# First stage of an eight-core MetaFormer kernel: order of the first slices, spread of the loads, fewer idle-time matmuls

## The chip, the cores and the metric

The kernel runs on all 8 cores of one Trainium2 chip. Each of the four videos of eight frames goes to a pair of cores: both read all eight frames, each owns four of them and computes their output, and the cores exchange nothing. The metric is the device time of one execution in microseconds, that of the slowest core; a lower time is better.

## The reference

Two layers on `x` of 32 x 56 x 56 x 96 (four videos of eight frames). The first stage of the kernel is the head of layer 0, the channel norm and the input projections:

```python
x = x + conv0(_ln_c(x), ...)          # layer 0
#   xs  = x @ w_f  + b_f    -> q, ctx, gates      (own frames)
#   xt  = x @ w_ft + b_ft   -> ctx_t, gates_t     (all eight frames of the video)
#   two levels of depthwise conv + gelu in space (3x3, 5x5) and in time (3, 5),
#   gated sums and means, out = q * mod * mod_t, projection
t = t + ffn0(_ln_t(t))                # fp8 products, fp16 sums, relu between
x = x + conv1(_ln_c(x), ...)          # 5x5 depthwise, gate = conv*alpha + bias
t = t + ffn1(_ln_t(t))
```

## The kernel before

An image is cut into 28 slices (`R = 28`) of two image lines, 112 positions (`POS`). The kernel has stages A (norm and projections, slice by slice), B (the convolutions, 48 pairs of channels), C (modulation, projection and the first FFN), G (the second layer's 5x5 convolution) and the second FFN. Here stage A and its exit into B matter. Every engine runs its own list of instructions in order; the lists are written as turns, in which turn k does one step of slice k, another of slice k+3 and so on. Engines wait for one another on semaphores.

In stage A slice n goes this way. SP loads `a_x` (`load_x`, 336 KB, six buffers) and, for odd n, the transposed copy `a_xc` (`load_xc`, 336 KB, four buffers); for even n TensorE transposes `a_x` (`tr_a`) and ScalarE copies it to `a_xc` (`xc_a`, in two halves). VectorE takes the statistics (`bn_a`, L307), ScalarE the square root of the variance (`sd_a`, L316). The root of each position is sent by a small DMA from ScalarE's queue into the 97th partition of `a_xc` (`sd_row`, L842, the row DMA below), where it multiplies the bias in the projection. GpSimd copies the own frames into `a_xT` (`xT_a`, L1292), which needs the row DMA. TensorE computes `s_ctx` (L586), `q` (L578) and `t_ctx` (L596) from it. ScalarE evicts the first (`s_out`, L854) and q (`q_out`, L848), VectorE the third (`t_out`, L1060, after `rstd_t`, L1055). SP stores q to memory (`store_q`, L398); q has two buffers, so `q_out(n)` waits for the store of slice n-2.

SP's list sets the order of all loads: slices 0 and 1 with constants and weights, then slices 2 and 3 after a wait for the row DMA of slice 0 (L462), `load_xc(3)` and slice 4 after the row DMA of slice 1 (L466), slice 5 after that of slice 2 (L470), then the two loads of the FFN weights (`p_ffn`, L473). After that its turn k loads slice k+6, stores q of slice k-1 and, at given turns, issues one of: lane rows, taps (`load_tmix`), strip copies from memory to memory (`copy_piece`), and the band weights of stage B (`load_w0`, `load_w1`, turns 14 to 21). Stage B cuts the edges of these bands on GpSimd (L344).

TensorE does some matmuls whose result nobody reads (`keep_warm`, L543): 4 after the first transposes, 4 after the weights are centred, and 16 at the end of the stage (`WARM_B`), ahead of the wait of `after_A` and the gate matmuls L615 and L616. Stage B's first convolution `s1(0)` (L638) comes after them in TensorE's list and needs ScalarE's L888. The FFN weights are transposed on TensorE in turns 4 and 7 (L571, L572) and cast on ScalarE in turns 5 and 8; the biases are cast on VectorE in turn 10.

Of the kernel before, what the change touches and what calls it, by code (L numbers as in the profile page):

```python
# [43 lines left out]
FFN_COLS = HB * C + HID + C + HB  # L44
# [24 lines left out]
def metaformer(nc, x, x_cols, strips, frame_taps, lanes, weights, ffn_weights_in, constants, out):  # L69
# [60 lines left out]
    p_ffn = place("p_ffn", [128, 2, FFN_COLS], F32)  # L130
# [54 lines left out]
    with ExitStack() as ctx:  # L185
# [6 lines left out]
        A_TR, A_Q, A_S, A_T, A_W = (0, 1), 2, 3, (4, 5), (6, 7)  # L192
# [6 lines left out]
        f_bank = lambda l, n: 5 * (n % 2) if l else 0  # L199

        G_CONV, G_PROD = (0, 1, 2, 3), (4, 5)
        WARM_A, WARM_B, WARM_TAIL, WARM_MEANS, WARM_ROWS, WARM_TR, WARM_G = 4, 16, 4, 6, 4, 5, 20

        t_cols = lambda bank, lo=0, hi=TP: ps[lo:hi, bank, 0:2 * NT].rearrange("p (g k) -> p g k", g=2)
        s_cols = lambda bank: ps[0:POS, bank, 0:2 * NS].rearrange("p (g s) -> p g s", g=2)
# [147 lines left out]
            return engine.tensor_tensor(g_x[:, i % BANDS], xn1[:, :, 4 * i:4 * i + 4].rearrange("p s g -> p g s"),  # L353
                                        d_mr[:].unsqueeze(1).to_broadcast([POS, 4, NS]), ALU.subtract)

        BANDS_FROM = 14
        T_PART = ((0, 4), (4, TT))

        def turns(count, lead, tail, turn):
# [20 lines left out]
        def _(sp):  # L380
# [19 lines left out]
            def copy_piece(kind, j):  # L400

                pitch, line = PITCH[kind], LINE[kind]
                lo, hi = (4 * PIECE * j * pitch + 2 * POS if j else POS), 4 * PIECE * (j + 1) * pitch + 2 * POS
                rows = COPIES // 2 if kind == 0 else COPIES
                for r in range(COPIES // rows):
                    first = copies[kind].offset + rows * r * line + lo
                    dst = bass.AP(tensor=copies[kind].tensor, offset=first, ap=[[line, rows], [1, hi - lo]])
                    src = bass.AP(tensor=strips.tensor, offset=strips.offset + kind * max(LINE) + lo - POS + POS * r, ap=[[0, rows], [1, hi - lo]])
                    sp.dma_start(dst, src).then_inc(s_copied[kind][j], 16)
# [49 lines left out]
            load_x(1)  # L459
            load_xc(1)  # L460

            sp.wait_ge(a_xc_in[0], 16)  # L462
            load_x(2)
            load_x(3)

# [3 lines left out]

            sp.wait_ge(a_xc_in[2], 16)  # L470
            load_x(5)
            for l in range(2):
                sp.dma_start(p_ffn[:, l], ffn_weights_in[l][:, 0:FFN_COLS]).then_inc(s_load_f, 16)  # L473

            def load_tmix(h):

                rows = slice(TP // 2 * h, TP // 2 * h + TP // 2)
                sp.dma_start(tmix[rows].rearrange("p c i t -> p (c i t)"), frame_taps[rows]).then_inc(s_tmix_in, 16)

            def turn(k, a):  # L480
                a(load_x, k + XBUF)
                a(store_q, k - 1)
                if k > 0:
                    a(load_xc, k - 1 + CBUF)
                if k == 2:
                    with nc.allow_non_contiguous_dma(reason="two numbers to a partition, once"):
                        sp.dma_start(gate_in[:], ffn_weights_in[0][:, FFN_COLS:]).then_inc(s_gate_in, 16)
                if k == 4:
                    sp.dma_start(lane_rows[:].rearrange("p t j -> p (t j)"), lanes).then_inc(s_tmix_in, 16)
                if k in (5, 7):  # L490
                    load_tmix(k // 2 - 2)
                if k in (9, 11):
                    copy_piece(k // 2 - 4, 0)
                if k == BANDS_FROM:

                    sp.wait_ge(s_quant, 4)
                    sp.wait_ge(s_bq, 4)
                if k in (BANDS_FROM, BANDS_FROM + 3, BANDS_FROM + 6):
                    load_w0((k - BANDS_FROM) // 3)
                if k in (BANDS_FROM + 1, BANDS_FROM + 4, BANDS_FROM + 7):  # L500
                    load_w1((k - BANDS_FROM) // 3)
            turns(R, 0, 1, turn)

            for q in range(BANDS, QUADS):
# [31 lines left out]
        def _(pe):  # L536
# [63 lines left out]
            def turn(k, a):  # L600
                if k >= 0:
                    a(tr_a, k + 1, 0)
                a(s_ctx, k)
                a(q, k)
                if k >= 0:
                    a(tr_a, k + 1, 1)
                a(t_ctx, k, 0)
                a(t_ctx, k, 1)
                if k in (4, 7):
                    ffn_weights((k - 1) // 3 - 1)  # L610
            turns(R, 1, 0, turn)
            pe.wait_ge(s_quant, 4)
            keep_warm(A_W[1], WARM_B)
# [196 lines left out]
        def _(act):  # L810
# [46 lines left out]
            def turn(k, a):  # L857
                if k >= 0:
                    a(xc_a, k + 1, 0)
                if k <= 0:  # L860
                    a(s_out, k)
                a(sd_a, k + 3)
                if k > 0:
                    a(s_out, k)
                a(sd_row, k + 3)
                if k == -3:
                    xc_a(0, 0)
                    xc_a(0, 1)
                a(q_out, k)
                if k >= 0:  # L870
                    a(xc_a, k + 1, 1)
                if k in (5, 8):
                    ffn_weights((k - 2) // 3 - 1)
            turns(R, 3, 0, turn)

            nc.scalar.activation(table_warm[:, 1:2], ones[:], ACT.Gelu)
# [150 lines left out]
        def _(dve):  # L1027
# [47 lines left out]

            def turn(k, a):
                a(rstd_t, k - 1, 0)
                if k > 2:
                    a(bn_a, k + 4)
                a(t_out, k - 1, 0)  # L1080
                a(rstd_t, k - 1, 1)
                a(rstd_a, k + 2)
                a(t_out, k - 1, 1)
                if k <= 2:
                    a(bn_a, k + 4)
                if k == -3:
                    centre_weights()
                if k == 10:
                    ffn_biases()
            turns(R, 3, 1, turn)  # L1090
            after_A(dve)
# [393 lines left out]
```

## Time and profile before

| what | value |
|---|---|
| runs | 648.57, 648.63, 650.47 us; median 648.63 |
| profiled execution | 647.26 us |
| its cores' spans | 638.4 to 645.3 us (core 7) |
| stage A on core 7 | to about 123 us |
| TensorE busy on the page's core | 581.7 us (90%) |
| VectorE busy | 524.6 us (82%) |
| ScalarE busy | 459.4 us (71%) |
| GpSimd busy | 318.4 us (49%) |

The spans run from a core's first to its last instruction; the execution's time has some 2 us more around the longest. The profile has a page for one core and a trace of all cores that can be asked for a timeline, for waits, and for the busy time of each engine in a stretch. In a timeline a line gives the start and the length of a group of like instructions, the engine (a name that ends in q is the engine's queue, which issues DMAs), the line of the kernel, the operation, output and input, and the count; in brackets stands how long the engine had been idle and what ended that. The granted clock of TensorE is given as a share of 2.4 GHz.

### The profile page before, as it was taken

The page shows a single profiled execution, that of the slowest core. Times are in us where ns is not written, and L with a number is a line of the kernel's source. Part 1 is how long each engine was busy: PE and PEld are TensorE (multiplying, and loading weights), DVE is VectorE, ACT ScalarE, POOL GpSimd, SP SyncE. Part 2 cuts the span into 40 slices and gives each one's busy share as a digit, 9 for nine tenths or more (in the row PEclk, how much of TensorE's full clock was granted, in tenths as well). Part 3 has the DMA queues.
Part 4 walks back from the last instruction along what each step waited for, and adds up shares of the span by engine and source line. Part 5 has one row for each costly group of instructions (what it writes and reads, how often), then busy time and mean ns, then how long its engine had stood idle before and what let it go on. Part 6 is the DMA issues. An engine that isn't in the chain of part 4 may idle for free. (4 is left out here: it accounts for less than half of the span.)

```text
span 643.7 us, 14838 instructions; the slowest of 8 cores (638.4 to 645.3 us)
## 1 busy us (share of the span) xinstructions
PE 581.7 (90%) x4940; PEld 494.1 (77%) x4940; DVE 524.6 (82%) x1462; ACT 459.4 (71%) x962; POOL 318.4 (49%) x408
## 2 busy tenths in 40 slices
PE   5899999999999999999999999999679996777865
PEld 5688888898888888888878887787469995344543
DVE  3466665459999999999978999999975657999996
ACT  2476657688888888888638888888733222888896
POOL 1132322345555555555524788887874663022245
PEclk9699999999999999999999999999969998575575
DMA  4899997237755455444028422222007991021223
GB/s 136 222 232 257 232 278 199 87 90 181 182 161 160 128 163 160 130 129 117 2 66 223 117 77 66 76 77 66 12 1 197 243 249 33 1 53 47 55 55 97
DMA packets 42265, 81.41 MB, mean 126 GB/s; under 512 B 20202, under 2 KB 28970, under 8 KB 41998
## 3 DMA queue, kind: packets, MB, share of 16 engines
q1 hardware_dynamic: 38606, 80.36, 46.6%
q8 instruction: 40, 0.66, 0.5%
q10 hardware_dynamic: 3584, 0.10, 0.4%
q14 instruction: 35, 0.29, 0.2%
HBM read 70.71 MB, written 15.23 MB: 134 GB/s over the span
## 5 line engine op out<-in xcount | busy, mean ns | idle before, releaser
L1365 POOL TENSOR_TENSOR spat<-spat,f_y 112x384 f32<-112x384 f32 (+1 forms) x58 | 61.2, 1056 | 92.0 <-DVE f_y L1214 92.0
L1315 POOL TENSOR_TENSOR p1t<-g1t,tgate 64x392 f32<-64x392 f32 x48 | 48.6, 1012 | 87.0 <-DVE acct L1139 80.1
L730 PEld LDWEIGHTS ps<-w2q,f_h 128*128 128x128 fp8e5 x672 | 43.2, 117 | 51.9 <-issue 32.1
L730 PE MATMUL ps<-w2q,f_h 128*128 128x96 fp8e5 x672 | 50.3, 240 | 22.8 <-ACT f_y L974 20.3
L1292 POOL COPY a_xT<-a_xc 97x448 f32<-97x448 f32 x28 | 27.8, 996 | 85.5 <-DMA a_xc<-st_rstd 43.5
L316 ACT ACTIVATE st_rstd<-stats,cols 112x4 f32<-112x4 f32 (+2 forms) x115 | 34.2, 298 | 46.9 <-DVE stats L307 46.6
L655 PE MATMUL ps<-g1s,b_w 112*112 112x108 f32 (+1 forms) x576 | 64.4, 261 | 0.3 <-DVE spat L1128 0.3
L655 PEld LDWEIGHTS ps<-g1s,b_w 112*112 112x112 f32 x576 | 63.6, 178 | 0.6 <-issue 0.6
L960 ACT ACTIVATE f_h<-ps 128x1344 f16<-128x1344 f32 (+1 forms) x49 | 60.9, 1243 | 0.1
L721 PE MATMUL ps<-f_xT,w1q 96*128 96x448 fp8e5 (+1 forms) x174 | 55.4, 439 | 4.6 <-ACT f_xT L952 2.4
L655 PE MATMUL ps<-g_x,g_w 112*112 112x108 f32 (+1 forms) x576 | 58.1, 263 | 1.2 <-issue 1.1
L655 PEld LDWEIGHTS ps<-g_x,g_w 112*112 112x112 f32 x576 | 57.2, 178 | 2.1 <-issue 1.8
L1190 DVE TENSOR_SCALAR f_h<-f_h,b1q 128x448 f16<-128x448 f16 (+1 forms) x147 | 54.9, 426 | 0.9 <-ACT f_h L960 0.7
L307 DVE BATCH_NORM_STATS2 stats<-spat 112x6 f32<-112x192 f32 x168 | 52.1, 350 | 2.9 <-POOL spat L1365 2.8
L596 PEld LDWEIGHTS ps<-w_all,a_xc 97*128 97x128 f32 x392 | 48.8, 198 | 7.4 <-issue 5.9
L596 PE MATMUL ps<-w_all,a_xc 97*128 97x128 f32 x392 | 50.3, 281 | 0.5 <-DVE second L1060 0.5
L1145 DVE TENSOR_TENSOR second<-acct,ps 64x196 f32<-64x196 f32 x96 | 49.6, 516 | 0.7
L1010 ACT ACTIVATE ps<-ps,cols,gate_in 112x448 f32<-112x448 f32 x24 | 16.8, 700 | 45.4 <-PE ps L655 45.4
L1321 POOL TENSOR_TENSOR p2t<-g2t,tgate 64x392 f32<-64x392 f32 x48 | 48.6, 1013 | 0.0
L1098 DVE TENSOR_TENSOR b_wt<-tmix,lane_rows 128x512 f32<-128x512 f32 x48 | 33.7, 705 | 15.7 <-PE ps L647 15.5
L893 ACT ACTIVATE b_tx<-second 128x392 f32<-128x392 f32 x48 | 44.5, 928 | 0.0
L307 DVE BATCH_NORM_STATS2 stats<-a_x 112x6 f32<-112x192 f32 x112 | 31.9, 347 | 14.9 <-DMA a_x<-in_x 14.9
(126 smaller groups left out, 1610.9 us busy)
## 6 DMA issues: line engine op xcount, KB each, us to landing
b_w<-strip_copies SPq DMA_DIRECT2D x24, 593.2 KB, 5.2
g_w<-strip_copies SPq DMA_DIRECT2D x24, 593.2 KB, 7.5
b_w<-strip_copies SPq DMA_DIRECT2D x24, 397.2 KB, 5.8
a_x<-in_x SPq DMA_DIRECT2D x28, 336.0 KB, 6.6
a_xc<-in_x_cols SPq DMA_DIRECT2D x14, 336.0 KB, 5.5
q_scratch<-a_q SPq DMA_DIRECT2D x28, 168.0 KB, 5.3
c_q<-q_scratch SPq DMA_DIRECT2D x28, 168.0 KB, 2.3
c_x<-in_x SPq DMA_DIRECT2D x28, 168.0 KB, 2.3
```

Of the source, the lines that this page charges most:

```text
L307: op = nc.vector.bn_stats(stats[:, s.slot + n % s.depth, i, :], src[:, 2 * i:2 * i + 2, :].rearrange("p t c -> p c t"))
L596: mm = nc.tensor.matmul(ps[:, A_T[h], TP * (b - lo):TP * (b - lo + 1)], a_xc[:, n % CBUF, TPOS * b:TPOS * b + TPOS, :].rearrange("c j t -> ...
L655: mm = nc.tensor.matmul(o[:, lo:hi], w[:, POS * (1 - off):POS * (2 - off)], rhs[:, lo + off * OWN:hi + off * OWN], start=(i == 0), stop=(i ...
L721: mm = nc.tensor.matmul(ps[:, f_bank(l, n) + m, 0:POS * frames(n)], w1q[l][:, 128 * m:128 * m + 128], f_xT[:, n % DEPTH, 0:POS * frames(n) ...
L730: mm = nc.tensor.matmul(ps[:, F_Y, C * j:C * j + C], f_h8[:, n % 2, HALF * m + POS * j:HALF * m + POS * j + 128], w2q[l][:, m, :], start=( ...
L893: nc.scalar.activation(b_tx[:, p % 2], t_block_cols(p, TP), ACT.Copy).then_inc(b_tx_in, 1)
L960: nc.scalar.activation(h16_slot(l, n), ps[:, f_bank(l, n):f_bank(l, n) + HB, 0:POS * frames(n)], ACT.Copy).then_inc(sF[l].h16, 1)
L1145: op = nc.vector.tensor_tensor(temp[0:OWNP, :, 2 * p + g], acct[0:OWNP, p % 2, g], ps[OWNP * g:OWNP * g + OWNP, B_TM[p % 3], 0:NT], ALU.add)
L1190: op = nc.vector.tensor_scalar(h16_slot(l, n)[:, m, :], h16_slot(l, n)[:, m, :], b1q[l][:, m:m + 1], 0.0, ALU.add, ALU.max)
L1315: nc.gpsimd.tensor_tensor(p1t[0:OWNP, p % 2], g1t[0:OWNP, p % 2], both(tgate[0:OWNP, 0]), ALU.mult).then_inc(b_p1t, 1)
L1321: nc.gpsimd.tensor_tensor(p2t[0:OWNP, p % 2], g2t[0:OWNP, p % 2], both(tgate[0:OWNP, 1]), ALU.mult).then_inc(b_p2t, 1)
L1365: nc.gpsimd.tensor_tensor(x_unit(n), x_unit(n), f_y[:, n % DEPTH, 0:frames(n)], ALU.add).then_inc(sF[l].out, 1)
```

## The change

It has five pieces, all in stage A.

- SP issues slices 2 and 3 once the square root of slice 0 is computed (`nA.sd`), instead of once its row DMA has landed.
- In the first turns VectorE takes the statistics of slice k+3 at the end of turn k (before: k+4), so that the evictions of slice k-1 and the centring of the weights stand ahead of them; slices 6 and 7 are both taken in turn 3, and later turns are as before. ScalarE evicts `s_out(k)` ahead of `sd_a(k+3)` for turns up to 3 (before: up to 0).
- The loads of the FFN weights move from the start to turns 4 and 6, the taps from 5 and 7 to 8 and 10, the strip copies from 9 and 11 to 11 and 13, the band loads from turns 14, 15, 17, 18, 20, 21 to 15, 17, 20, 22, 25, 27.
- The transposes, casts and biases of the FFN weights follow: turns 8 and 11, 9 and 12, and 13.
- `WARM_B` goes from 16 to 4; four idle-time matmuls are added at the end of turn 0.

```diff
-        WARM_A, WARM_B, ... = 4, 16, ...
+        WARM_A, WARM_B, ... = 4, 4, ...
-        BANDS_FROM = 14
+        BANDS_FROM = 15
...
-            sp.wait_ge(a_xc_in[0], 16)
+            sp.wait_ge(nA.sd, 1)
             load_x(2)
             load_x(3)
...
             load_x(5)
-            for l in range(2):
-                sp.dma_start(p_ffn[:, l], ffn_weights_in[l][:, 0:FFN_COLS]).then_inc(s_load_f, 16)
...
-                if k in (5, 7):
-                    load_tmix(k // 2 - 2)
-                if k in (9, 11):
-                    copy_piece(k // 2 - 4, 0)
+                if k in (4, 6):
+                    sp.dma_start(p_ffn[:, k // 2 - 2], ffn_weights_in[k // 2 - 2][:, 0:FFN_COLS]).then_inc(s_load_f, 16)
+                if k in (8, 10):
+                    load_tmix(k // 2 - 4)
+                if k in (11, 13):
+                    copy_piece((k - 11) // 2, 0)
                 if k == BANDS_FROM:
                     sp.wait_ge(s_quant, 4)
                     sp.wait_ge(s_bq, 4)
-                if k in (BANDS_FROM, BANDS_FROM + 3, BANDS_FROM + 6):
-                    load_w0((k - BANDS_FROM) // 3)
-                if k in (BANDS_FROM + 1, BANDS_FROM + 4, BANDS_FROM + 7):
-                    load_w1((k - BANDS_FROM) // 3)
+                if k in (BANDS_FROM, BANDS_FROM + 5, BANDS_FROM + 10):
+                    load_w0((k - BANDS_FROM) // 5)
+                if k in (BANDS_FROM + 2, BANDS_FROM + 7, BANDS_FROM + 12):
+                    load_w1((k - BANDS_FROM) // 5)
...
 # TensorE, turn k
                 a(t_ctx, k, 1)
-                if k in (4, 7):
-                    ffn_weights((k - 1) // 3 - 1)
+                if k == 0:
+                    keep_warm(A_W[1], WARM_A)
+                if k in (8, 11):
+                    ffn_weights((k - 8) // 3)
...
 # ScalarE, turn k
-                if k <= 0:
+                if k < 4:
                     a(s_out, k)
                 a(sd_a, k + 3)
-                if k > 0:
+                if k >= 4:
                     a(s_out, k)
...
-                if k in (5, 8):
-                    ffn_weights((k - 2) // 3 - 1)
+                if k in (9, 12):
+                    ffn_weights((k - 9) // 3)
...
 # VectorE, turn k
                 a(rstd_t, k - 1, 0)
+                if k == 3:
+                    a(bn_a, k + 3)
                 if k > 2:
                     a(bn_a, k + 4)
                 a(t_out, k - 1, 0)
                 a(rstd_t, k - 1, 1)
                 a(rstd_a, k + 2)
                 a(t_out, k - 1, 1)
-                if k <= 2:
-                    a(bn_a, k + 4)
+                if -3 < k <= 2:
+                    a(bn_a, k + 3)
                 if k == -3:
                     centre_weights()
-                if k == 10:
+                if k == 13:
                     ffn_biases()
```

## Rows read from the trace of the kernel before

**Rows 1.** The cores: span and mean granted clock.

```profile
core 0: 638.4 us, clock 0.914
core 6: 640.6 us, clock 0.916
core 7: 645.3 us, clock 0.911
```

**Rows 2.** Timeline of TensorE, first gate matmul on cores 0, 6, 7 in turn.

```profile
122.18 1.59 PE L615 MATMUL ps<-second,consts 128*128 128x392 f32 x2
119.93 1.59 PE L615 MATMUL ps<-second,consts 128*128 128x392 f32 x2
125.67 1.59 PE L615 MATMUL ps<-second,consts 128*128 128x392 f32 x2
```

**Rows 3.** Timeline of ScalarE, core 7: q copies of slices 0, 1, 2, 4, 15, 16, 21.

```profile
17.44 0.54 ACT L848 ACTIVATE a_q<-ps 96x448 f32<-96x448 f32 x1 [0.59 <-ACT st_rstd L316]
...
22.30 0.54 ACT L848 ACTIVATE a_q<-ps 96x448 f32<-96x448 f32 x1
...
31.60 0.54 ACT L848 ACTIVATE a_q<-ps 96x448 f32<-96x448 f32 x1 [3.78 <-DMA q_scratch<-a_q]
...
36.89 0.55 ACT L848 ACTIVATE a_q<-ps 96x448 f32<-96x448 f32 x1
...
76.62 0.55 ACT L848 ACTIVATE a_q<-ps 96x448 f32<-96x448 f32 x1
...
82.22 0.54 ACT L848 ACTIVATE a_q<-ps 96x448 f32<-96x448 f32 x1 [2.11 <-DMA q_scratch<-a_q]
...
100.83 0.56 ACT L848 ACTIVATE a_q<-ps 96x448 f32<-96x448 f32 x1
```

**Rows 4.** Timelines of the other engines and queues, core 7, first 24 us.

```profile
6.91 0.60 ACTq L842 DMA_DIRECT2D a_xc<-st_rstd  x1
9.49 0.78 SPq L386 DMA_DIRECT2D a_x<-in_x  x2
9.52 1.00 POOL L1292 COPY a_xT<-a_xc 97x448 f32<-97x448 f32 x1 [8.62 <-DMA a_xc<-st_rstd]
10.21 0.52 ACTq L842 DMA_DIRECT2D a_xc<-st_rstd  x1
13.46 1.15 DVE L307 BATCH_NORM_STATS2 stats<-a_x 112x6 f32<-112x192 f32 x4 [3.11 <-DMA a_x<-in_x]
14.46 0.99 POOL L1292 COPY a_xT<-a_xc 97x448 f32<-97x448 f32 x1 [3.93 <-DMA a_xc<-st_rstd]
14.78 5.71 SPq L386 DMA_DIRECT2D a_x<-in_x  x2
...
16.80 1.01 PE L586 MATMUL ps<-w_all,a_xT 97*112 97x112 f32 x8 [1.94 <-ACT spat L854]
19.99 1.15 DVE L307 BATCH_NORM_STATS2 stats<-a_x 112x6 f32<-112x192 f32 x4 [4.18 <-DMA a_x<-in_x]
21.88 3.35 PE L596 MATMUL ps<-w_all,a_xc 97*128 97x128 f32 x14 [1.32 <-DVE second L1060]
23.20 0.60 SPq L398 DMA_DIRECT2D q_scratch<-a_q  x1
```

**Rows 5.** Stretches of 4 us, core 7: each engine's busy time, clock, DMA share, GB/s.

```profile
24.00:28.00 4.00, 4.00 (x16) 3.14 (x16) 2.39 (x9) 1.36 (x5) 0.00 (x0) 0.50 0.95 270
```

**Rows 6.** Stretches of 10 us, core 7: PE, PEld, DVE, ACT, POOL, clock, DMA share, GB/s.

```profile
70.00:80.00 10.00, 10.00 (x82) 8.73 (x81) 6.88 (x27) 6.85 (x21) 2.00 (x2) 1.00 0.84 235
80.00:90.00 10.00, 9.06 (x71) 7.56 (x71) 5.20 (x20) 4.91 (x15) 2.97 (x3) 1.00 1.00 262
```

**Rows 7.** Timeline of TensorE and ScalarE at the stage's exit, core 7.

```profile
122.10 3.73 PE L543 MATMUL ps<-consts 128*128 128x128 f32 x32
124.82 0.64 ACT L888 ACTIVATE b_su<-spat 56x232 f32<-56x232 f32 x1
127.80 0.38 PE L638 MATMUL ps<-b_su,b_w 112*112 112x112 f32 x2
```

More of the change, by code:

```diff
@@ L201, in metaformer @@
         G_CONV, G_PROD = (0, 1, 2, 3), (4, 5)
-        WARM_A, WARM_B, WARM_TAIL, WARM_MEANS, WARM_ROWS, WARM_TR, WARM_G = 4, 16, 4, 6, 4, 5, 20
+        WARM_A, WARM_B, WARM_TAIL, WARM_MEANS, WARM_ROWS, WARM_TR, WARM_G = 4, 4, 4, 6, 4, 5, 20
         t_cols = lambda bank, lo=0, hi=TP: ps[lo:hi, bank, 0:2 * NT].rearrange("p (g k) -> p g k", g=2)
```

## The prediction

> **What bounds the kernel now.** I read the cores first: they span 638.4 to 645.3 us, and the time is that of the slowest, so I work on core 7 [rows 1]. Next, where each core leaves the first stage: the first gate matmul (L615) starts at 122.18, 119.93 and 125.67 us on cores 0, 6 and 7 [rows 2]. Span less that start is 516.2, 520.7 and 519.6 us: what follows takes nearly the same wherever it begins, so a first stage that ends earlier moves the end. Core 6 starts 5.74 us before core 7 and ends 4.7 before it (0.82 of it), core 0 starts 3.49 before it and ends 6.9 before it (more than all). I carry 0.9 of a gain.
>
> Third, the pace inside the stage, by ScalarE's copy of q (L848), once for each of the 28 slices [rows 3]. From slice 4 (36.89) to slice 15 (76.62) it takes 39.73 us for 11 slices, with TensorE busy throughout and the clock at its upper level, 2.4 GHz (granted 1.00) [rows 6]. Less the two weight transposes in between (some 0.6 us each, an estimate from 12 short matmuls), that is 3.49 us a slice. At that pace slices 0 to 4 would take 14.0 us and 15 to 21 20.9. They take 19.45 (17.44 to 36.89) and 24.21 (76.62 to 100.83). So 5.5 us are lost at the start and 3.3 in the stretch of the band loads, where the DMA engines are busy 1.00 of the time at 262 GB/s against 0.84 before [rows 6]. These two and the stage's exit are what the change touches.
>
> The start, in order [rows 4]. SP holds slices 2 and 3 back until the row DMA of slice 0 (ScalarE's queue, L842, issued 6.91) has landed: issue at 9.49, statistics at 13.46. SP then waits for the row DMA of slice 1 (issued 10.21, copied from at 14.46) before it issues slice 4 (14.78), whose statistics start at 19.99. VectorE is in order, so t_out(0), queued behind the statistics of slice 4, frees TensorE's t_ctx(1) only at 21.88. The store of q of slice 0 is issued at 23.20, behind two weight loads, and q_out(2), which needs its buffer, waits for it until 31.60, all of ScalarE behind it [rows 3]. TensorE idles 1.94 us before 16.80, and soon after the granted clock is at 0.50, the lower level (1.2 GHz), as in all of 24 to 28 us [rows 4, 5].
>
> **The change, part by part (core 7).**
>
> (a) The start. SP now waits for nA.sd, which is set just before the row DMA is issued at 6.91: slices 2 and 3 are issued near 7.0, 2.5 us earlier. Slice 2's statistics began 4.0 us after issue [rows 4], so they could begin at 11. VectorE now runs the copies of the centred weights and the reciprocal ahead of the statistics of slice 1: those start at about 9.9 instead of 8.7, an estimate from the copies' wait on TensorE. So row DMA 1 is issued at 11.5, not 10.21. It took 4.25 us with two loads issued just ahead [rows 4], and 2.6 us is what row DMA 0 took with fewer; I take 2.6 (the queue is nearly empty then): 14.1. SP's wait for it is unchanged, so slice 4 is issued at 14.5 against 14.78: no gain there. It lands 19.3, statistics until 20.5, and q_out(1), still behind sd_a(4) on ScalarE, at 21.5 against 22.30.
>
> The gain comes behind it. t_out(0) now stands ahead of the statistics of slice 4, and s_out(1) ahead of sd_a(4), so t_ctx(1) runs near 17.7 (was 21.88) and s_ctx(2) near 19.4. Row DMA 2 goes out at 13.2 instead of 14.98, SP's next gate opens near 16 instead of 20.1 (its issue of slices 4 and 5 ends at 14.78 + 5.71 = 20.49 [rows 4]), the two p_ffn loads (385.5 KB each by their shape) no longer stand there, and the store of q(0) is issued near 17 (was 23.20) and lands near 24. q_out(2) comes at 24.3 (was 31.60). With TensorE at 2.4 GHz from there, t_ctx(2) ends at 25.1, and slice 4's copy comes at 30.8: 6.1 us before 36.89. That is the upper end. But TensorE still idles, from s_ctx(2)'s end near 20.2 until q_out(1) frees q(2) at 22.1: 1.9 us, as much as the 1.94 after which the clock fell. If it falls for the 10 us of before [rows 5], half of that is lost: 35.8, a gain of 1.1. I take a fall of about 4 us (2 us of time): 32.7, a gain of 4.2. The lower end is 0, by a row DMA that lands late (rival B).
>
> The four matmuls added after t_ctx(0) cost 4 x 3.73/16 = 0.93 us (16 of them took 3.73 us [rows 7]) and lie in the idle time before s_ctx(1) (1.94 us [rows 4]): nothing, or 0.9 if that idle time is gone. What is queued behind them is tr_a(2) and s_ctx(1); ScalarE's xc_a(2) waits for those.
>
> A rule speaks against (a). The row DMA here seems to land with the big loads near it: SP, which waits for row DMA 2, goes on near 20.1, and slice 4's load is used at 19.99; row DMA 1 took 4.25 us with slices 2 and 3 under way [rows 4]. The Trainium skill, "DMA: Bandwidth & Descriptors", section "Queues, rings and completion order", says that a DMA's semaphore increment lands only after every earlier write of that DMA engine, across its queues. By that rule row DMA 0, now issued together with slices 2 and 3, would land with them, near 12.2, and (a) would give about nothing. The two traced landings agree with it.
>
> (b) The spread of loads. The p_ffn loads move to slices 4 and 6, taps to 8 and 10, strip copies to 11 and 13, band loads from 14-21 to 15-27. By the shapes in the code the stage needs 1344 KB for every two slices (two x, one x_cols, two q stores): 197 GB/s at 3.49 us a slice. Slices 14 to 21 carried 2970 KB more, 306 GB/s in all, above the 262 that full engines moved [rows 6]: hence 3.3 us. Now slices 10 to 17 carry 2230 KB more (taps, two copies, two bands), 279 GB/s, still above; slices 18 to 25 carry 1390 KB while the x loads end at 21. The mean over slices 4 to 21 comes to 259, just below 262. Excess over 262: 17 x 27.9 = 0.47 MB or 1.8 us, against 44 x 27.9 = 1.2 MB or 4.7 us before, so three fifths go: I take 2.0 of 3.3 us. Bounds: -1 (p_ffn in the full stretch) to 3.3. Moved past on SP: loads and q stores only, each turn still issues its own first. The wait for s_quant and s_bq at slice 15 stands behind ffn_weights (8 and 11 on TensorE, 9 and 12 on ScalarE) and ffn_biases (13 on VectorE), all earlier in time: nothing; one or two us if VectorE lags. The transposes are the same ones on an equally full TensorE: nothing.
>
> (c) The exit. Of 16 matmuls (3.73 us from 122.10) 12 go: 2.80 us. L615 needs t_out(27), done near 123.0; it can start at 123.2 instead of 125.67. s1(0) then waits for TensorE's L615 and L616 until 125.4 and for ScalarE's L888 (124.82 + 0.64 = 125.46) [rows 7]: 125.5 to 125.6 against 127.80. I take 2.2 us; bounds 1.5 to 2.8. TensorE has no new idle time here, since the four that stay end when t_out(27) does.
>
> Sum: 4.2 + 2.0 + 2.2 = 8.4 us, 0.9 of it 7.6. Core 7's span 645.3 becomes 637.7; the profiled execution's 647.26 becomes 639.7; it lies 1.37 under the median of the three runs, 648.63, which becomes 641.0.
>
> **The rivals.**
>
> A+. The clock stays up at the start and the stalls go: 6.1 + 3.3 + 2.5 = 11.9 us, 0.95 carried: 637.3. For it: cores differ in when their clock falls. Against: the 1.9 us gap.
>
> B. Row DMA 0 lands with slices 2 and 3 (12.2 instead of 9.52): s_ctx(0) starts after 13, TensorE idles 2 us from 11.2, the clock falls there, and slices 0 to 2 run at 1.2 GHz; slice 4 comes where it came. Then (b) + (c) = 4.2, carried 3.8: 644.8. For it: the two landings above. Against: it is issued as slice 2 is, not after, and row DMA 0 took 2.6 us with two loads in flight.
>
> C, slower. Loads spread over 24 slices leave no slack anywhere: q stores land late, q_out waits for its buffer of two, TensorE stalls in each slice. The slice in which the band loads began took 5.60 us (76.62 to 82.22 [rows 3]), 2.1 over the pace. If every second one of slices 10 to 27 lost that, 8 x 2.1 = 16.9 us less the 3.3 of before and the 4.2 + 2.2 of (a) and (c) is 7.2 us slower, carried 6.5: 655. It makes the kernel slower by 2 us from (3.3 + 6.4 + 2)/8 = 1.5 us for each such slice on. For it: 279 GB/s wanted in 10 to 17. Against: slices 4 to 15 ran without a stall with the DMA engines at 0.84 in the last of them [rows 6], and the mean of 259 stays below 262.
>
> D. The change does what it says, but the end does not move, because the later stages give it back (memory shared by cores, the clock): 648, within 1. For it: core 6 kept 0.82 only. Against: core 0 kept more than all.
>
> E. The stage after the exit runs at 1.2 GHz for want of the 12 matmuls: some 5 us of 10 lost, 8.4 - 5 = 3.4, carried 3.1: 645.5. Against: no new idle time. The Trainium skill, "TensorE: Matmul & The Clock Gate", section "What's actually happening", has throttled as the default state, released by activity; the granted 1.00 of slices 4 to 15 agrees.
>
> **How the numbers follow.** Forecast 0.50 (639 to 643.5), A+ 0.13, B 0.18, E 0.05, D 0.08, C 0.06. The likeliest is the forecast, 641.0. The range 636.5 to 646.0 takes in the bounds of (a) to (c), A+, B and E; it leaves out C, D and a part of A+, near 0.2. A measurement here can tell about 0.3%, 1.9 us. Faster by more: forecast, A+, B and E, 0.86, less 0.01 for their edges: 0.85. Within: D and the edge, 0.09. Slower: C, 0.06.
>
> **What would show it.** (a) slices 2 and 3 issued near 7.0, t_ctx(1) before 19, the store of q(0) before 18, q_out(2) near 24, slice 4's copy near 32.7. Wrong if the row DMA 0 copy starts after 12 or if the granted clock is 0.50 for 10 us. (b) slices 15 to 21 in about 22.2 us, DMA share below 1.00 in 75 to 95, and fewer waits of a_q on q_scratch. (c) L615 at 2.3 us after the last q copy, not 4.8. The whole is wrong if L615 comes near 117 on core 7 and the span is not near 638.

## The result and the profile after

| | before | after |
|---|---|---|
| median of four runs | 648.81 us | 640.93 us (640.44 to 641.74) |
| ratio | | 0.9874 [0.9855, 0.9894] |
| profiled execution | 647.26 us | 641.74 us |
| slowest core in it | core 7, 645.3 us | core 3, 639.7 us |

The change makes the kernel 1.3% faster. The time is the forecast's; the way to it is not in all its steps. Executions in which one die ran at a lower clock, or that lie over 1.5% above a kernel's fastest, are left out of the medians and the mean cores below.

The cores after (against [rows 1]): span and mean granted clock.

```profile
core 0: 637.5 us, clock 0.919
core 3: 639.7 us, clock 0.928
core 6: 636.1 us, clock 0.920
core 7: 634.2 us, clock 0.915
```

Core 7, the slowest before, is now the fastest: 11.1 us shorter, where the forecast had 7.6. Another core ends last, so the profiled execution gained only 5.5 us. That the median (640.93 us) came within 0.1 us of the forecast (641.0) is therefore luck. Where core 7's 11.1 came from is read as before, first by the copies of q (ScalarE, L848 before, L850 now; slices 0, 1, 2, 4, 15, 16, 21 and 27 on core 7, against [rows 3]):

```profile
16.06 0.54 ACT L850 ACTIVATE a_q<-ps 96x448 f32<-96x448 f32 x1 [0.59 <-ACT st_rstd L316]
22.07 0.54 ACT L850 ACTIVATE a_q<-ps 96x448 f32<-96x448 f32 x1 [0.59 <-ACT st_rstd L316]
25.70 0.54 ACT L850 ACTIVATE a_q<-ps 96x448 f32<-96x448 f32 x1 [0.65 <-PE ps L596]
31.77 0.54 ACT L850 ACTIVATE a_q<-ps 96x448 f32<-96x448 f32 x1
71.50 0.54 ACT L850 ACTIVATE a_q<-ps 96x448 f32<-96x448 f32 x1
74.86 0.55 ACT L850 ACTIVATE a_q<-ps 96x448 f32<-96x448 f32 x1
92.45 0.54 ACT L850 ACTIVATE a_q<-ps 96x448 f32<-96x448 f32 x1
112.88 0.54 ACT L850 ACTIVATE a_q<-ps 96x448 f32<-96x448 f32 x1
```

Slice 4 comes 5.12 us earlier (36.89 to 31.77). Slices 4 to 15 take 39.73 us as before. Slices 15 to 21 take 20.95 instead of 24.21 (3.26 gained), and 21 to 27 take 20.43 instead of 20.08 (0.35 lost). The wait of q's copy for its buffer is gone at slices 2 and 16 (before, the copies of slices 16 to 20 each waited for it, 1.14 to 2.38 us; after, none of them does). Then the exit (TensorE and ScalarE, core 7, against [rows 2, 7]; L617 was L615, L890 was L888, L640 was L638):

```profile
114.07 1.06 PE L543 MATMUL ps<-consts 128*128 128x128 f32 x8
115.18 1.64 PE L617 MATMUL ps<-second,consts 128*128 128x392 f32 x2
...
116.76 0.60 ACT L890 ACTIVATE b_su<-spat 56x232 f32<-56x232 f32 x1
...
117.50 0.42 PE L640 MATMUL ps<-b_su,b_w 112*112 112x112 f32 x2
```

The gate starts 2.30 us after the last copy of q, as forecast, against 4.76 before. It comes at 115.18 instead of 125.67: 5.12 + 3.26 - 0.35 + 2.46 = 10.49 us. What follows it took 519.6 us on core 7 before and takes 519.0 now.

Next the first 24 us (timelines of the queues, GpSimd, VectorE and TensorE of core 7, against [rows 4]):

```profile
7.06 0.78 SPq L386 DMA_DIRECT2D a_x<-in_x  x2
7.06 0.66 ACTq L844 DMA_DIRECT2D a_xc<-st_rstd  x1
11.70 1.16 DVE L307 BATCH_NORM_STATS2 stats<-a_x 112x6 f32<-112x192 f32 x4
12.11 0.98 POOL L1296 COPY a_xT<-a_xc 97x448 f32<-97x448 f32 x1 [11.21 <-DMA a_xc<-st_rstd]
13.15 1.04 PE L586 MATMUL ps<-w_all,a_xT 97*112 97x112 f32 x8 [1.72 <-POOL a_xT L1296]
13.73 4.76 SPq L386 DMA_DIRECT2D a_x<-in_x  x4
17.91 1.12 PE L543 MATMUL ps<-consts 128*128 128x128 f32 x8
18.55 0.42 SPq L398 DMA_DIRECT2D q_scratch<-a_q  x1
21.17 1.74 PE L596 MATMUL ps<-w_all,a_xc 97*128 97x128 f32 x14
```

Slices 2 and 3 are issued 2.43 us earlier. But row DMA 0, issued at the same moment, is used only at 12.11, 5.05 us after its issue (before: 9.52, 2.61 us). TensorE idles 1.72 us for it, and its clock falls (stretches of 2 us, core 7: busy time of PE, PEld, DVE, ACT and POOL, clock, DMA share, GB/s):

```profile
14.00:16.00 2.00, 2.00 (x10) 1.46 (x10) 0.45 (x2) 1.24 (x5) 0.41 (x1) 0.65 0.70 203
16.00:18.00 2.00, 2.00 (x11) 2.00 (x11) 0.75 (x2) 0.54 (x1) 0.00 (x0) 0.50 0.58 145
18.00:20.00 2.00, 2.00 (x21) 2.00 (x21) 1.75 (x7) 0.55 (x1) 0.00 (x0) 0.99 0.68 104
```

By 18 us the engine is back at 2.4 GHz, and from 14 us on it is busy without a break. Before, the lower level lasted from 18 to 28 on this core (0.50 to 0.52 in each such stretch; [rows 5] shows part of it). On the other cores after, the fall lies between 12 and 20 us.

The stretch of the band loads (stretches of 10 us, core 7, same columns, against [rows 6]):

```profile
70.00:80.00 10.00, 10.00 (x82) 8.67 (x81) 6.01 (x25) 7.74 (x23) 3.00 (x3) 1.00 1.03 278
80.00:90.00 10.00, 10.00 (x81) 8.73 (x81) 6.79 (x28) 6.24 (x19) 2.99 (x3) 1.00 1.00 244
```

TensorE is no longer idle in it (10.00 against 9.06 in 80 to 90), though the DMA engines are as full as before.

### The profile page after: what moved, and what is told of

The parts are those of the page before. It is cut to its first block and busy times, and to the rows that moved or that the text cites. A ratio compares the mean times of both kernels' runs of the same rounds, so it can differ in the third digit from the quotient of the medians.

```text
span 639.7 us, 14806 instructions; the slowest of 8 cores (634.2 to 639.7 us)
## 1 busy us (share of the span) xinstructions
PE 574.7 (90%) x4924; PEld 487.9 (76%) x4924; DVE 528.0 (83%) x1462; ACT 458.9 (72%) x962; POOL 318.1 (50%) x408
## 5 line engine op out<-in xcount | busy, mean ns | idle before, releaser
L732 PEld LDWEIGHTS ps<-w2q,f_h 128*128 128x128 fp8e5 x672 | 41.4, 113 | 53.2 <-issue 32.3
L732 PE MATMUL ps<-w2q,f_h 128*128 128x96 fp8e5 x672 | 48.4, 235 | 24.9 <-ACT f_y L976 22.2
L1194 DVE TENSOR_SCALAR f_h<-f_h,b1q 128x448 f16<-128x448 f16 (+1 forms) x147 | 58.3, 449 | 0.7 <-ACT f_h L962 0.6
L723 PE MATMUL ps<-f_xT,w1q 96*128 96x448 fp8e5 (+1 forms) x174 | 53.6, 427 | 5.2 <-ACT f_h L962 1.9
L1057 DVE RECIPROCAL a_rt<-ps 128x4 f32<-128x4 f32 (+1 forms) x56 | 9.9, 176 | 39.6 <-PE ps L596 39.6
```

What stands on the lines that cost most here:

```text
L723: mm = nc.tensor.matmul(ps[:, f_bank(l, n) + m, 0:POS * frames(n)], w1q[l][:, 128 * m:128 * m + 128], f_xT[:, n % DEPTH, 0:POS * frames(n) ...
L732: mm = nc.tensor.matmul(ps[:, F_Y, C * j:C * j + C], f_h8[:, n % 2, HALF * m + POS * j:HALF * m + POS * j + 128], w2q[l][:, m, :], start=( ...
L1194: op = nc.vector.tensor_scalar(h16_slot(l, n)[:, m, :], h16_slot(l, n)[:, m, :], b1q[l][:, m:m + 1], 0.0, ALU.add, ALU.max)
```

## The experiments

The time is that of the slowest of eight cores, and what follows the first stage differs between the cores of one execution by several microseconds. So two readings stand beside each ratio: the mean of the eight cores' spans over a kernel's runs, as a gain on the kernel before in the same group of runs, and, in one trace, the means over the cores of slice 4's copy of q, of the pace and of the gate's start (the first gate matmul, L615 before, L617 after). Each ratio, too, is to the kernel before in the same group of runs. In brackets stands the 95% interval of a ratio and the standard error of a gain.

| kernel | median us | ratio | mean core gains | slice 4 | 4 to 15 | 15 to 21 | gate |
|---|---|---|---|---|---|---|---|
| before | 648.81 | | | 35.48 | 39.72 | 23.12 | 123.48 |
| after | 640.93 | 0.9874 | | 32.74 | 40.44 | 20.87 | 116.79 |
| after, again | 641.18 | 0.9865 [0.9825, 0.9904] | 7.7 (0.6) | 31.62 | 40.35 | 20.87 | 115.60 |
| old gate on slices 2, 3 | 643.37 | 0.9910 [0.9879, 0.9942] | 6.5 (0.35) | 34.13 | 40.16 | 20.69 | 117.72 |
| 16 matmuls at the exit | 642.75 | 0.9906 [0.9875, 0.9936] | 5.3 (0.4) | 32.25 | 40.57 | 20.82 | 118.85 |
| old load schedule | 645.90 | 0.9945 [0.9919, 0.9971] | 4.4 (0.4) | 34.13 | 39.74 | 22.47 | 119.32 |
| old order | 640.70 | 0.9870 [0.9837, 0.9904] | 8.3 (0.55) | 32.68 | 40.43 | 20.58 | 116.44 |
| loads and exit only | 642.34 | 0.9889 [0.9856, 0.9921] | 6.3 (0.3) | 34.02 | 39.87 | 20.90 | 117.53 |
| row DMA 0 first | 640.70 | 0.9863 [0.9825, 0.9900] | 8.7 (0.35) | 31.40 | 39.92 | 20.84 | 114.91 |
| the same, early statistics | 641.30 | 0.9866 [0.9836, 0.9897] | 7.5 (0.5) | 32.67 | 40.23 | 20.95 | 116.64 |
| idle time filled | 639.08 | 0.9885 [0.9831, 0.9938] | 8.6 (0.5) | 30.38 | 40.55 | 20.82 | 114.50 |
| taps late | 641.67 | 0.9889 [0.9862, 0.9915] | 6.9 (0.3) | 32.22 | 40.05 | 20.95 | 115.95 |
| row DMA 0 first, taps late | 642.77 | 0.9895 [0.9863, 0.9926] | 7.7 (0.25) | 31.61 | 39.91 | 20.95 | 115.20 |

All edits are against the changed kernel.

**One piece undone at a time.** First the gate of slices 2 and 3:

```diff
-            sp.wait_ge(nA.sd, 1)
+            sp.wait_ge(a_xc_in[0], 16)
             load_x(2)
```

> The changed kernel with SP's old wait (slices 2 and 3 only after row DMA 0 has landed). In the changed kernel row DMA 0 was used at 12.11 us on core 7, TensorE idled 1.72 us for it and ran at 1.2 GHz for some 4 us. Theory: the early issue still pays, because slice 4 is issued a microsecond earlier and every statistic with it: without it row DMA 0 is used near 9.5 again, but TensorE idles later, before q(2), and slice 4's q copy comes 1 to 2 us later (33 to 34 instead of 31.8 to 33.4 over the cores); 641.5 to 643, 0.9885 to 0.991 of before. Rival: the early issue only makes row DMA 0 late and the clock fall; without it the start is as fast or faster, 639 to 641, at most 0.9875.

Measured: 0.9910, and the mean core's gain falls from 7.7 to 6.5. Row DMA 0 is back at 1.9 to 3.1 us from issue to use on all cores, and no clock falls before 26 us. But on cores 0, 3, 6 and 7 slice 4 comes at 35.6 to 36.5, on the other four at 31.7 to 32.4. Core 3 shows why (timelines of GpSimd, SP's queue, ScalarE and TensorE, then two stretches of 2 us):

```profile
9.30 1.00 POOL L1296 COPY a_xT<-a_xc 97x448 f32<-97x448 f32 x1 [8.40 <-DMA a_xc<-st_rstd]
...
20.79 0.42 SPq L398 DMA_DIRECT2D q_scratch<-a_q  x1
...
28.29 0.54 ACT L850 ACTIVATE a_q<-ps 96x448 f32<-96x448 f32 x1 [1.21 <-DMA q_scratch<-a_q]
...
28.88 1.81 PE L578 MATMUL ps<-a_xT,w_all 97*96 97x448 f32 x2 [3.23 <-ACT a_q L850]
...
26.00:28.00 2.00, 0.00 (x0) 0.00 (x0) 2.00 (x9) 0.30 (x1) 0.00 (x0) 0.99 1.02 302
28.00:30.00 2.00, 1.12 (x2) 0.60 (x3) 1.97 (x8) 1.71 (x5) 0.18 (x1) 0.50 0.93 228
```

The store of q(0) goes out at 20.79 (19.18 on this core of the changed kernel; 20.99 against 18.71 in the mean), q's copy of slice 2 waits for it until 28.29, TensorE idles 3.23 us for that copy, and the clock falls. So the early issue buys an earlier store and so a start without this second stall; that the stall alone makes the difference is read from the traces and was not tried by itself. It pays for that with the late row DMA and a fall at 12 to 20 us, and still slice 4 is 1.9 us earlier with it (32.2, the mean of the two traces of the changed kernel, against 34.13). Net 1.2 us of mean core, with an error (0.7) that leaves it between nothing and 2.5.

The exit:

```diff
-        WARM_A, WARM_B, ... = 4, 4, ...
+        WARM_A, WARM_B, ... = 4, 16, ...
```

> The changed kernel with all 16 matmuls at the exit of the first stage. Theory: the gate matmul starts 4.7 to 4.8 us after the last q copy instead of 2.3, the stages behind take the same, so the whole is 2.2 us slower than the changed kernel: 643.1, near 0.991. Rival: the later stages soak it up (their third stage grew by 2.0 us on the mean of the cores when the first ended 6.7 us earlier), so that 0 to 0.7 us come through: 641 to 641.7.

Measured: 0.9906. The gate comes 4.77 us after the last copy of q on all cores instead of 2.31, and the mean core gains 2.4 less (5.3 against 7.7): nearly all of it arrives at the end.

The loads (shortened; the lines below the first two pieces give the turns instead of the code):

```diff
-        BANDS_FROM = 15
+        BANDS_FROM = 14
             load_x(5)
+            for l in range(2):
+                sp.dma_start(p_ffn[:, l], ...).then_inc(s_load_f, 16)
...
-                if k in (4, 6): ... p_ffn     (8, 10): taps     (11, 13): strip copies
+                                              (5, 7): taps      (9, 11): strip copies
...
-    load_w0 at BANDS_FROM + 0, 5, 10     load_w1 at BANDS_FROM + 2, 7, 12
+    load_w0 at BANDS_FROM + 0, 3, 6      load_w1 at BANDS_FROM + 1, 4, 7
...
-    ffn_weights: TensorE 8, 11     ScalarE 9, 12     ffn_biases: VectorE 13
+    ffn_weights: TensorE 4, 7      ScalarE 5, 8      ffn_biases: VectorE 10
```

> The changed kernel with the loads, weight transposes, casts and biases where they stood before (FFN weights at the start, taps 5 and 7, copies 9 and 11, bands 14 to 21). Theory: this is the largest part: slice 4's q copy comes 2 to 3 us later, since the q store waits behind the FFN weights again, slices 4 to 15 take 39.7 us on all cores instead of 39.7 to 42.3, and slices 15 to 21 take 22 to 24 us instead of 20.3 to 21.2; 643 to 646, 0.991 to 0.996. Rival: with the new order of the first slices the loads no longer matter, since the stalls of the even cores in slices 6 to 15 of the changed kernel are as long as those of slices 15 to 21 before; 640.5 to 642.

Measured: 0.9945, the largest loss of the four pieces undone; the mean core gains 3.3 less. In the trace 2.0 of it is at the start (34.13 against 32.2), where the two FFN loads stand again, and 1.6 in slices 15 to 21; 0.7 comes back in slices 4 to 15. The wait of q's copy for its buffer tells the same (waits of ScalarE up to the gate on core 7, total, count and longest in us; before, after, and with the old loads, in three fences):

```profile
ACT a_q L848 <- DMA q_scratch<-a_q: 13.1, 7, 3.8
```

```profile
ACT a_q L850 <- DMA q_scratch<-a_q: 2.7, 3, 1.2
```

```profile
ACT a_q L850 <- DMA q_scratch<-a_q: 8.3, 7, 2.9
```

The order:

```diff
-                if k < 4:                  # ScalarE: s_out(k) ahead of sd_a(k + 3)
+                if k <= 0:
...
-                if k == 3:                 # VectorE
-                    a(bn_a, k + 3)
...
-                if -3 < k <= 2:
-                    a(bn_a, k + 3)
+                if k <= 2:
+                    a(bn_a, k + 4)
```

> The changed kernel with the old order on VectorE and ScalarE in the first turns (statistics of slice k+4 at the end of the turn, sd_a ahead of s_out). Theory: t_out(0) waits behind the statistics of slice 4 again, so t_ctx(1) and with it slice 4's q copy come 1 to 2.5 us later; but row DMA 1 goes out a microsecond earlier, so not more; 642 to 643.5. Rival: the order is worth nothing with the loads out of the way: 640.5 to 641.5.

Measured: 0.9870, slice 4 at 32.68, mean core 8.3: no loss. With the loads and the gate changed, the order of VectorE and ScalarE in the first turns is worth nothing that these runs can tell. The forecast's start rested on it.

**Loads and exit alone** (the old gate and the old order together; the four added matmuls stay):

> Only the new places of the loads (with the transposes, casts and biases), the short exit and the four added matmuls; SP's wait and the orders of VectorE and ScalarE as before. Theory: slice 4's q copy near 34.5 to 35 on the mean (35.48 before, 34.13 with the old wait alone): the start keeps most of its loss, slices 15 to 21 and the exit bring 2.3 + 2.45 us; 643 to 644.5, 0.990 to 0.9935. Rival: the loads alone free the start, 32.7, and the time is that of the changed kernel.

Measured: 0.9889, mean core 6.3 of 7.7. Gate and order together are worth 1.4 (0.7), in line with 1.2 and nothing.

**The changed kernel again**, in one group of runs with the kernel just above and the next two:

> The changed kernel unaltered, beside the others of this chip, and for a second trace of it. Theory: gate matmul at 116 to 117 us on the mean of the cores (116.79 before), row DMA 0 used near 12 on every core and the clock at 1.2 GHz from there to 18 or 20, none later; the third stage within 1 us of 161.6 on the mean, if its growth by 2.0 us comes from the change, or anywhere from 159 to 162 if it is the luck of a run. Ratio 0.985 to 0.990.

Measured: 641.18. In its trace the gate comes 7.88 us earlier than before in the mean of the cores and the span is 7.56 shorter (642.05 to 634.49), so 0.96 is carried. In the first trace of the changed kernel it was 6.69 and 4.57, so 0.68: 2.0 us of difference lay in stage C, 161.56 us against 159.61. Here stage C takes 160.38, and 159.82 to 160.77 in the traces of the other kernels of this section that compute everything, so most of that loss is not the change's.

**Is it the loads that hold row DMA 0?** SP itself issues the row DMA of slice 0, just ahead of the loads of slices 2 and 3; ScalarE leaves it out:

```diff
             sp.wait_ge(nA.sd, 1)
+            sp.dma_start(a_xc[C:C + 1, 0], st_rstd[:, 0, :]).then_inc(a_xc_in[0], 16)
             load_x(2)
...
-                a(sd_row, k + 3)
+                if k > -3:
+                    a(sd_row, k + 3)
```

> The changed kernel, with row DMA 0 issued by SP just ahead of slices 2 and 3, in their own queue, instead of by ScalarE at the same moment. Theory: it lands late in the changed kernel because its end is reported only after the writes of the loads issued with it; with nothing behind it begun it is used at 9.5 to 10.2 instead of 12.1, s_ctx(0) starts at 11 instead of 13.1 without idle time, the clock doesn't fall there, and slice 4's q copy comes 0.5 to 1.5 us earlier (31.2 to 32.2 on the mean against 32.74), unless the clock falls later instead, as on half of the cores with the old wait (28 to 36 us, slice 4 near 36). Time 0 to 1.3 us below the changed kernel. Rival: it lands late because the DMA engines share their time with the loads, so it still lands near 12: no change.

On core 7 (SP's queue and GpSimd):

```profile
7.89 0.64 SPq L463 DMA_DIRECT2D a_xc<-st_rstd  x1
8.57 1.02 SPq L386 DMA_DIRECT2D a_x<-in_x  x2
...
9.94 0.99 POOL L1298 COPY a_xT<-a_xc 97x448 f32<-97x448 f32 x1 [9.04 <-DMA a_xc<-st_rstd]
```

On this core it is used 2.05 us after its issue; over the eight cores the median is 2.6 us, against 5.3 in the first trace of the changed kernel, and it is used at 9.1 to 11.3 us, where that has 11.7 to 12.7. The edit also moves it from ScalarE's queue to SP's; but with the old gate it took 1.9 to 3.1 us in ScalarE's queue, with no loads issued beside it. So it was the loads, not the queue. The new place does not always help, though. In this kernel and the two below that issue it first, the cores that issue it after 6.6 us use it 2.0 to 3.1 us later; those that issue it earlier use it 2.6 to 5.7 us later, with the first loads still in flight (core 1 of this kernel issues it at 6.18 and uses it at 11.25; the weights, loaded ahead of it, are used at 8.73).

No clock falls before 26 us here. Yet the time is 640.70 against 641.18: the gate comes 0.7 us earlier in the mean (114.91 against 115.60), and the mean core's 8.7 against 7.7 is within the error. On cores 0, 5 and 7 TensorE stalls again near 27 us; on 0 and 5 its clock falls at 28. With the statistics of the first slices taken early as well (`bn_a(k + 4)` for turns under 0), nothing is added:

> As the kernel with row DMA 0 ahead of the loads, and the statistics of slices 1, 2 and 3 one turn earlier on VectorE (slice 1 ahead of the centred weights, as before), from slice 4 on as changed. Theory: row DMA 1 is issued near 10.2 instead of 11.5, slice 4 at 12.5 to 13 and its statistics a microsecond earlier, so q_out(1) comes near 20.5 and slice 4's q copy at 30.5 to 31.5; 0.5 to 1 us below the kernel with row DMA 0 first alone. Rival: row DMA 1 lands with slices 2 and 3 whenever it is issued, so nothing is gained.

Measured: 641.30, mean core 7.5.

**What the fall of the clock costs.** Ten more matmuls nobody reads stand ahead of `s_ctx(0)`, where TensorE idled:

```diff
-            keep_warm(A_T[0], WARM_A)
+            keep_warm(A_T[0], WARM_A + 10)
```

> The changed kernel with 10 more idle-time matmuls between the centred weights and s_ctx(0), where TensorE waits 1.6 to 3.5 us for row DMA 0. Theory: row DMA 0 is as late as before (used near 12), but the clock stays at 2.4 GHz from 12 to 20 us, and slice 4's q copy comes 1 to 2 us earlier than the 31.6 to 32.7 of the two traces of the changed kernel: 30.4 to 31, as on the two cores of the second trace whose clock did not fall there (30.41, 30.53). Gate matmul 114.3 to 115.3 on the mean of the cores. Time 0.5 to 1.5 us less, which this chip's spread may hide. Rival: the lost time at the start is the lateness itself, not the clock: slice 4 where it was.

On core 0 (TensorE, then two stretches of 2 us):

```profile
9.20 3.59 PE L543 MATMUL ps<-consts 128*128 128x128 f32 x28
...
12.00:14.00 2.00, 2.00 (x18) 1.76 (x17) 1.63 (x7) 0.70 (x3) 1.37 (x2) 1.00 0.04 2
14.00:16.00 2.00, 2.00 (x18) 1.84 (x17) 0.73 (x4) 1.38 (x5) 0.10 (x1) 1.00 0.57 141
```

The row DMA is as late as ever (used at 11.4 to 12.7 on the eight cores), but the clock stays at 2.4 GHz on all of them, and slice 4 comes at 30.38 instead of 32.2. So the fall cost 1.8 us there. The changed kernel's second trace agrees: on cores 1 and 7 its clock does not fall, and slice 4 comes at 30.53 and 30.41, on the other six at 31.12 to 32.77. The time, 639.08 (0.9885 [0.9831, 0.9938]), is the lowest median of all, but it can't be told from the changed kernel's.

**Taps late** (from turns 8 and 10 to 23 and 24):

```diff
-                if k in (8, 10):
-                    load_tmix(k // 2 - 4)
+                if k in (23, 24):
+                    load_tmix(k - 23)
```

> The changed kernel with the two tap loads (768 KB) moved from slices 8 and 10 to 23 and 24, behind the last x load. Theory: slices 4 to 15 take 39.7 us on every core (39.7 to 42.3 in the changed kernel, mean 40.4, by q copies that wait for their stores), slices 15 to 21 as before; the slowest cores leave the stage 1 to 2.5 us earlier, the mean 0.7. Time 0.5 to 1.5 us less. Rival: the even cores lose to the odd ones of their pair whatever the schedule, and the stalls move: no change.

In the changed kernel cores 0, 2 and 4 lose 1.1 to 2.5 us in slices 4 to 15 to late stores of q (core 4, a copy of q in the changed kernel):

```profile
49.78 0.54 ACT L850 ACTIVATE a_q<-ps 96x448 f32<-96x448 f32 x1 [2.97 <-DMA q_scratch<-a_q]
```

With the taps late the waits of core 4 up to the gate fall from 9.6 to 3.0 us, and slices 4 to 15 take 40.05 instead of 40.44 and 40.35. That is 0.3 to 0.4 us, and no gain in time. **Row DMA 0 first and taps late together** give none either:

> The changed kernel with row DMA 0 issued by SP ahead of slices 2 and 3, and the taps at 23 and 24. Theory: both gains add: gate matmul near 114 on the mean of the cores, no core above 116.5; 1 to 2.5 us less than the changed kernel, ratio 0.983 to 0.986. Rival: one of the two takes the other's place, as slices 4 to 15 took 39.9 us already with row DMA 0 first: then no more than that kernel's 0 us.

Measured: 642.77 and a mean core of 7.7.

**What lengthens stage C.** VectorE's f16 bias-and-relu (L1194, 128x448) has a mean of 436 to 500 ns over the cores of the traces before and after, and stage C (from its first matmul of the sums to the first of stage G) is longer where it is higher: in the changed kernel's trace 160.09 us at 460 ns (core 4), 163.59 at 500 (core 5). GpSimd's norm scaling runs beside it. In this kernel that scaling works on 4 of 96 channels only (the rest is left out, and a buffer that it would have filled is set to zero once):

```diff
-    nc.gpsimd.tensor_tensor(dst, src, wide(st_rstd...), ALU.mult, **cast)
+    nc.gpsimd.tensor_tensor(dst[:, :, 0:4], src[:, :, 0:4], wide(st_rstd...)[:, :, 0:4], ALU.mult, **cast)
```

> The changed kernel with GpSimd's scaling (both norms of the third stage) done for 4 of 96 channels only, so the first FFN computes on zeros and the second layer's conv on old values: that part of the computation is left out. It asks why the third stage takes 158 to 163.6 us from core to core. With GpSimd's work cut by some 1.8 us a slice the mean falls to 325 to 400 and the stage by 2 to 10 us, with a spread over the cores under 2 us. Rival: the relu waits for something else (ScalarE, memory): mean as before, 436 to 500.

Groups of VectorE in stage C on core 5, 330 to 470 us (count, busy us, mean ns), in the changed kernel and then in this one:

```profile
L1194 DVE TENSOR_SCALAR f_h<-f_h,b1q 128x448 f16<-128x448 f16 x81 | 36.3, 500 | 0.0
...
L1218 DVE TENSOR_TENSOR f_y<-f_y,b2q 112x384 f16<-112x384 f16 x27 | 16.5, 611 | 0.0
```

```profile
L1194 DVE TENSOR_SCALAR f_h<-f_h,b1q 128x448 f16<-128x448 f16 x81 | 22.7, 333 | 0.0
...
L1218 DVE TENSOR_TENSOR f_y<-f_y,b2q 112x384 f16<-112x384 f16 x27 | 9.4, 347 | 0.0
```

The mean is 333 ns on every core, stage C takes 149.95 to 150.97 us (160.09 to 163.59 in the changed kernel), and the time of the one run is 631.16. So GpSimd's work stretches VectorE's here, and with most of that scaling gone the spread of stage C between the cores falls from 3.5 us to 1.0. This is one run of a kernel that leaves work out; which core draws which value in the full kernel is open.

## Why the prediction was right, and where it was wrong

**The bound.** That an earlier exit of the first stage moves the end held: 0.68 of the gate's gain arrives in the first trace of the changed kernel, 0.96 in the second. From the gate to the end takes 518.6 us in the mean of the cores before, and 519.4 in the mean of the twelve traces with all or part of the change that compute everything (518.8 to 520.7), so the carry of 0.9 was a fair size. What the sum left out is which core ends last. Core 7 had the latest slice 4 before (36.89, mean 35.48) and one of the three latest gates (125.67, mean 123.48); after, it has the earliest gate (115.18, mean 116.79). Its own span fell to 634.2, not to 637.7; the time is that of core 3.

**(a) The start, 4.2 us.** Measured 5.12 on core 7, and 2.7 and 3.9 in the mean of the cores in the two traces. The size was near, the path was not, so the size is luck:
- The step that failed is row DMA 0 taken to land with no delay, so that t_ctx(1) runs near 17.7. It came at 12.11, t_ctx(1) at 21.17. By the prediction's own sign (a copy after 12) this step was wrong; the signs of t_ctx(1) before 19 and of the store before 18 (18.55) missed with it.
- The Trainium skill's rule ("DMA: Bandwidth & Descriptors", section "Queues, rings and completion order") spoke for this: a DMA's semaphore increment lands only after every earlier write of that DMA engine, across its queues. The trace agrees: used at 12.11, where the prediction's reading of the rule gave 12.2. Whether this order of writes makes it late or the engines' time, shared with the loads, no run separates. I had set 2.6 us against it from row DMA 0 of before: there the first loads were still in flight (DMA share 0.76 from 7 to 8 us, 0.21 from 8 to 9, core 7), but no load was issued with it.
- The gap of 1.9 us before q(2), and the fall of the clock after it, did not come. The fall came earlier, around s_ctx(0): within 14 to 18 us on cores 5 and 7 and within 12 to 20 on the others.
- The reordering, to which I gave t_ctx(1) and with it the gain, measured at nothing that these runs can tell. What brought slice 4 forward were the FFN loads out of the way (2.0 in the mean) and the early issue (1.9), both of which bring the store of q(0) forward (18.55 instead of 23.20; the forecast had 17). The store's chain was in the prediction, and it came near: q_out(2) at 25.70 (forecast 24.3), where it waits for TensorE's t_ctx and no longer for the store, and slice 4 at 31.77 (32.7).
- Row DMA 1 was near its estimate: issued 11.56 (11.5), used 13.41 (14.1), slice 4 issued 13.73 (14.5).
- The four added matmuls were costed at nothing because of the idle time ahead of s_ctx(1). That idle time is gone: they run 1.12 us from 17.91 on a TensorE without a break. Taking them away was not tried.

**(b) The spread, 2.0 of 3.3 us.** On core 7 all 3.26 came, less 0.35 after slice 21. In the mean 2.25 came in slices 15 to 21, and 0.6 to 0.7 was lost in 4 to 15, where loads now stand: 1.6, near the forecast. The working failed in its ceiling: 262 GB/s was no limit. The engines moved 278 GB/s at a share of 1.03 in 70 to 80, and the trace before already had 376 at a share of 1.06 (core 7, 30 to 32 us). The sign of a share below 1.00 in 75 to 95 missed: it is 1.00 at 260 GB/s, and before it was 1.00 at 257. The third sign, fewer waits of q's copy, held: 7 waits of 13.1 us became 3 of 2.7. So the stores come in time at the same rate of the engines; that the place of the loads does this is shown by undoing it, how it does so is open.

**(c) The exit, 2.2 us.** Measured 2.46 at the gate and 2.27 at s1(0) (2.46 less 0.19, since s1(0) now starts 2.32 after the gate instead of 2.13), and 2.4 (0.7) in the mean core: each step of this term that the traces show held.

**The rivals.** B's mechanism came on all eight cores; its price did not: slice 4 did not stay where it was: with the early issue it comes 1.9 us before that of the old gate, late row DMA and fallen clock included, and the loads bring 2.0 more. A+ supposed a clock that stays up; the kernel with filled idle time had that and left slice 4 at 30.38 in the mean, 1.8 us better than the changed kernel, with the time not told apart. C showed in small (1.1 to 2.5 us on three cores, nothing near the 2 us in every second slice); its sum counts 8 such slices where every second one of 10 to 27 is 9. D fell with the carry. E fell with the stage behind the exit, from the gate to stage C: 198.0 us in the mean against 197.8.

## What to carry to other kernels

A small DMA that lets compute start is better issued ahead of the large loads than beside them: on core 7 the same bytes took 2.05 us or 5.05. Here that gained no time that could be told, and it did little on cores where earlier loads were still in flight. When one early stall is removed, look for the stall behind it (here a store that frees a buffer), since it decides what the removal is worth. On a kernel of many cores the sum is better made on the mean of the cores, with the slowest treated as a draw: here core 7, the slowest of the trace before, had the latest slice 4, and gained 5.12 us at the start where the mean gained 2.7 and 3.9.

## What had not been expected of the hardware

VectorE and GpSimd hold each other up in stage C. Core 3 of the changed kernel shows both directions (timelines of GpSimd and VectorE):

```profile
382.80 0.83 POOL L329 TENSOR_TENSOR f_x<-f_xn,st_rstd 112x384 fp8e5<-112x384 f32 x1
382.87 2.03 DVE L1194 TENSOR_SCALAR f_h<-f_h,b1q 128x448 f16<-128x448 f16 x3
...
383.94 0.83 POOL L329 TENSOR_TENSOR second<-spat,st_rstd 112x384 f32<-112x384 f32 x1
...
387.87 0.81 DVE L1194 TENSOR_SCALAR f_h<-f_h,b1q 128x448 f16<-128x448 f16 x3
388.01 1.35 POOL L329 TENSOR_TENSOR f_x<-f_xn,st_rstd 112x384 fp8e5<-112x384 f32 x1
```

Where GpSimd starts first, and starts another operation while they run, three relus take 2.03 us; where VectorE does, they take 0.81 and GpSimd's operation takes 1.35 instead of 0.83. The Trainium skill, "SBUF — State Buffer", section "Who interferes with whom", says that issue order, not the shape of the operation, decides which of the two blocks; these rows agree. The size here: 40 ns on the mean of 81 relus is 3.2 us, nearly as far as cores 4 and 5 lie apart in stage C (3.5), and more than most pieces of this change are worth.
